# A decoder's second layer in six stages, its combine weights spread through memory, and the first layer's first norm moved

## What was changed

The second layer gets six stages in 16 + 5 rounds: Z, D, M (GELU feed-forward and the query of the cross-attention), N (the rest of the cross-attention), E (router and hidden units), F (weighting, second matmuls, norm and output). Inside a round the engines take the pieces in another order: TensorE begins with N's scores, then M's, E's and D's transposes, and F's second matmuls stand between the attention outputs of N and D. The selection matrix and its matmuls go. In their place E's turned weights are written to device memory (`cw_rows`), and four transfers read them back, each row on 32 partitions, into `cw_units`, 1 MB in all; VectorE multiplies the hidden units by it in place. The hidden units have two buffers. In the first layer the residual and the statistics of the first norm are worked out at the end of the round that makes the attention's output, not in the next round, and the maximum of the cross-attention's scores stands inside the second rotation. The diff, cut to its core:

```diff
-    second = [[Turn(t - lag) if 0 <= t - lag < TILES else None for lag in range(4)] for t in range(TILES + 3)]
+    second = [[Turn(t - lag) if 0 <= t - lag < TILES else None for lag in range(6)] for t in range(TILES + 5)]
...
     if C:
-        rstd(pool, k, b, s.var_ab, 2 * C.u + 2, s.rstd_ab)
         pool.wait_ge(s.x1_done, C.n)
         pool.tensor_tensor(b.x1b, b.x1, k.bv0[:, :], ALU.add).then_inc(s.x1b_done, 1)
...
     if B:
         rstd(pool, k, b, s.var_ab, 2 * B.u + 1, s.rstd_ab)
+        rstd(pool, k, b, s.var_ab, 2 * B.u + 2, s.rstd_ab)
...
-    def rotate(t, banks, ps, parts):
+    def rotate(t, banks, ps, parts, between=None):
         dve.wait_ge(ps, 2 * A.n)
         first, second = cut(banks[0][:, :], P), cut(banks[1][:, :], P)
         dve.tensor_tensor(cut(t[0], P), first, over(k.cosT0, 4), ALU.mult)
         dve.tensor_tensor(cut(t[2], P), second, over(k.sinT0, 4), ALU.mult).then_inc(parts, 1)
+        if between:
+            between()
         dve.tensor_tensor(cut(t[1], P), first, over(k.sinT0, 4), ALU.mult).then_inc(parts, 1)
         dve.tensor_tensor(cut(t[3], P), second, over(k.cosT0, 4), ALU.mult).then_inc(parts, 1)
...
     if B:
         shift_half(0)
-    if C:
-        link(dve.scalar_tensor_tensor(b.y, b.o[:, 0:P], b.mv[:, 0:1], k.gamma[:, :], ALU.subtract, ALU.mult))
-        dve.wait_ge(s.rstd_ab, 2 * C.u + 1)
-        link(dve.scalar_tensor_tensor(b.y, b.y, b.rstd, C.tile(k.x_all), ALU.mult, ALU.add))
-        ln_stats(dve, link, b, b.y, s.var_ab)
     if B:
         shift_half(1)
     if A:
         rotate(b.k, (b.a[3], b.a[2]), s.k_ps, s.k_parts)
-    if C:
+    def cross_max():
         dve.wait_ge(s.sB_ps, C.n)
...
     if A:
-        rotate(b.q, (b.a[0], b.a[1]), s.q_ps, s.q_parts)
+        rotate(b.q, (b.a[0], b.a[1]), s.q_ps, s.q_parts, cross_max if C else None)
+    elif C:
+        cross_max()
...
     if B:
         dve.wait_ge(s.o2_ps, B.n)
         ln_stats(dve, link, b, b.o[:, 0:P], s.var_ab)
+        link(dve.scalar_tensor_tensor(b.y, b.o[:, 0:P], b.mv[:, 0:1], k.gamma[:, :], ALU.subtract, ALU.mult))
+        dve.wait_ge(s.rstd_ab, 2 * B.u + 1)
+        link(dve.scalar_tensor_tensor(b.y, b.y, b.rstd, B.tile(k.x_all), ALU.mult, ALU.add))
+        ln_stats(dve, link, b, b.y, s.var_ab)
...
     late = [(k.w1_exp1.rearrange("p (e h) -> p e h", h=H1), A["L1_ffn_w1"].rearrange("e d h -> d e h")),
-            (cut(k.w2_exp1, D), A["L1_ffn_w2"].rearrange("(m e) h d -> (e h) m d", e=EPB)),
-            (k.sel, k.sel_table[:, 0:M1 * P])]
+            (cut(k.w2_exp1, D), A["L1_ffn_w2"].rearrange("(m e) h d -> (e h) m d", e=EPB))]
...
+    x.hid, x.x5T, x.cwT, x.cw2 = [c(2048) for _ in range(2)], c(D), c(P), c(2 * E1)
+    x.shid, x.x5b = [c(512) for _ in range(2)], [c(D) for _ in range(2)]
-    d.bank, n.bank, x.bank = k.bank[0][0:2], k.bank[0][2:4], k.bank[1]
+    d.bank, n.bank, x.wide = k.bank[0][0:2], k.bank[0][2:4], k.bank[1][0:2]
+    m.bank, x.bank = k.bank[1][2], k.bank[1][3]
...
-def second_sync(sp, k, s, E, out):
+def second_sync(sp, k, s, B, E, F, out):
+    x = B[4]
     if E:
-        sp.wait_ge(s.out_done, E.n)
-        sp.dma_start(out.rearrange("(t b) s d -> t (b s) d", b=2)[E.u], E.tile(k.out_all))\
+        sp.wait_ge(s.keptE, 2 * E.n)
+        if E.u:
+            sp.wait_ge(s.cw_in, 16 * EPB * E.u)
+        sp.dma_start(k.cw_rows.rearrange("e (m t) -> m e t", m=M1), x.cwT[0:E1, :]).then_inc(s.cw_out, 16)
+        sp.wait_ge(s.cw_out, 16 * E.n)
+        if F:
+            sp.wait_ge(s.g_done, 4 * F.n)
+        for e in range(EPB):
+            sp.dma_start(k.cw_units[e * H1:(e + 1) * H1, :], k.cw_rows[e].partition_broadcast(H1)).then_inc(s.cw_in, 16)
+    if F:
+        sp.wait_ge(s.out_done, F.n)
+        sp.dma_start(out.rearrange("(t b) s d -> t (b s) d", b=2)[F.u], F.tile(k.out_all))\
           .then_inc(k.stored, 16)
...
-    def unit_weights(first):
-
-
-        for m in range(4):
-            for half in range(2):
-                rows = slice(half * E1, (half + 1) * E1)
-                at = 4 * (first + half) + m
-                mm = pe.matmul(x.bank[1 + half][:, m * P:(m + 1) * P], k.sel[rows, at * P:(at + 1) * P],
-                               x.cwT[rows, :], start=True, stop=True)
-        mm.then_inc(s.cwx_ps, 1)
...
+    def outputs(b, between):
         for part in range(2):
...
                         mm = pe.matmul(b.bank[seq][32 * r:32 * r + 32, at], lhs[keys, cols],
                                        b.pT[keys, r * 2 * P + h * SEQ:r * 2 * P + (h + 1) * SEQ],
                                        start=(h == 0), stop=(h == 3))
+                if h % 2 and (part, h) != (1, 3):
+                    routed(*between[2 * part + h // 2])
         return mm
+    def wide(bank, weights, src, done):
+        for c in range(4):
+            w = slice(c * P, (c + 1) * P)
+            mm = pe.matmul(x.wide[bank][:, w], weights[:, w], src, start=True, stop=True)
+        mm.then_inc(done, 1)
+    def routed(first, last):
+        if F:
+            for c in range(first, last):
+                if c % 4 == 0:
+                    pe.wait_ge(s.g_done, 4 * F.u + c // 4 + 1)
+                w = slice(c * P, (c + 1) * P)
+                mm = pe.matmul(x.y, x.hid[F.u % 2][:, w], k.w2_exp1[:, w], start=False, stop=(c == M1 - 1))
+                if c == M1 - 1:
+                    mm.then_inc(k.y_ps, 1)
+    if N:
+        pe.wait_ge(s.qE_done, N.n)
+        if N.u:
+            pe.wait_ge(s.varN, N.u)
+        scores(n.bank, m.qE, cut(k.kE_all, 2 * P)[:, N.u, :], s.scoredN, N, False)
+    if M:
+        pe.wait_ge(s.h2_done, M.n)
...
+        pe.transpose(m.bank[:, 0:P], d.h2[M.u % 2], k.ident).then_inc(s.h2T_ps, 1)
+    if E:
+        pe.wait_ge(s.x5_done, E.n)
...
+        pe.transpose(x.bank[:, P:2 * P], n.x5[E.u % 2], k.ident).then_inc(s.turnedE, 1)
...
+    if E and E.u:
+        pe.wait_ge(s.hid_done, 4 * E.u)
+    if M:
+        pe.wait_ge(s.h2T_done, M.n)
+        wide(0, k.w_f1, m.hT, s.f1_ps)
     if E:
+        pe.wait_ge(s.keptE, 2 * E.u + 1)
+        if not E.u:
+            pe.wait_ge(k.late_loaded, 16 * 2)
+        wide(1, k.w1_exp1[:, 0:512], x.x5T, s.hid_ps)
...
+    if E:
+        pe.matmul(x.bank[:, 2 * P:2 * P + E1], x.x5T, k.w_router[:, :], start=True, stop=True).then_inc(s.rt_ps, 1)
+        if M:
+            pe.wait_ge(s.gelu_done, M.n)
+        wide(0, k.sw1_1, x.x5T, s.shid_ps)
...
     if D_:
         pe.wait_ge(s.v_done, D_.n)
         pe.wait_ge(s.roped, 2 * D_.n)
         scores(d.bank, d.q[0], d.k[0], s.scoredD, D_, True)
+    if F:
+        pe.wait_ge(s.keptE, 2 * F.n)
+        pe.wait_ge(s.shid_done, F.n)
+        if E:
+            pe.wait_ge(s.routed, 2 * E.u + 1)
+        elif F.u:
+            pe.wait_ge(s.varF, F.u)
+        pe.matmul(x.y, x.cwT[0:E1, :], k.b2_exp1[:, :], start=True, stop=False)
+        for c in range(4):
+            w = slice(c * P, (c + 1) * P)
+            pe.matmul(x.y, x.shid[F.u % 2][:, w], k.sw2_1[:, w], start=False, stop=False)
+    routed(0, 6)
+    if M:
+        pe.wait_ge(s.x4_done, M.n)
+        pe.transpose(m.bank[:, 2 * P:3 * P], m.x4, k.ident).then_inc(s.x4T_ps, 1)
+    if D_:
+        pe.wait_ge(s.expD, D_.n)
+        turn_probabilities(d, s.expD, s.pTD_ps)
+        outputs(n, ((6, 7), (7, 8), (8, 8))).then_inc(s.oN_ps, 1)
+    else:
+        routed(6, 8)
+    if D_:
+        pe.wait_ge(s.ownD, D_.n)
+        pe.wait_ge(s.pTD_done, 2 * D_.n)
+        outputs(d, ((8, 9), (9, 10), (10, 11))).then_inc(s.oD_ps, 1)
+    else:
+        routed(8, 11)
+    routed(11, 12)
+        pe.matmul(n.bank[0][:, 2 * P:3 * P], n.oT, k.wo1x, start=True, stop=True).then_inc(s.oN_ps, 1)
+    routed(12, 13)
+    if M:
+        pe.wait_ge(s.x4T_done, M.n)
+        pe.matmul(m.bank[:, 3 * P:], k.wq1, m.x4T, start=True, stop=True).then_inc(s.qE_ps, 1)
+    routed(13, 14)
+    if D_:
+        pe.wait_ge(s.oTD_done, D_.n)
+        pe.matmul(d.bank[0][:, 2 * P:3 * P], d.oT, k.w_o[:, :], start=True, stop=True).then_inc(s.oD_ps, 1)
+    routed(14, M1)
...
+    if E:
+        act.wait_ge(s.turnedE, 2 * E.n)
+        if E.u:
+            act.wait_ge(s.cw_out, 16 * E.u)
+        act.activation(x.cwT, m.bank[:, 0:P], ACT.Copy).then_inc(s.keptE, 1)
+def second_vector(dve, link, k, s, B, Z, D_, M, N, E, F):
+    z, d, m, n, x = B
+    def weighted(q):
+        if F:
+            dve.wait_ge(s.hid_done, 4 * F.u + q + 1)
+            dve.wait_ge(s.cw_in, 16 * EPB * F.n)
+            w = slice(q * 512, (q + 1) * 512)
+            hid = x.hid[F.u % 2][:, w]
+            dve.tensor_tensor(hid, hid, k.cw_units[:, w], ALU.mult).then_inc(s.g_done, 1)
...
+    if N:
+        w, mx, ins = biased(1)
+        link(ins)
+        dve.tensor_tensor(cut(w, SEQ), cut(w, SEQ), along(mx, SEQ), ALU.subtract).then_inc(s.shiftedN, 1)
+    weighted(0)
+    if M:
...
+    weighted(1)
     if D_:
...
+    weighted(2)
+    if M:
+        normed(dve, m, m.x4, m.y, s.rstdM, M.n).then_inc(s.x4_done, 1)
...
     if E:
...
```

(216 more changed lines are left out.)

273 lines of the change are left out of this document (86 added, 187 removed).

## The program it belongs to

```python
x = ln(x + attn0(x))            # 16 heads of 64, rope, relu(out @ W_o1) @ W_o2, normed again, gamma
x = ln(x + cross0(x, ctx))
x = ln(x + moe0(x))             # 16 experts, top 2, capacity 320, plus shared experts
x = ln(x + block1(x))           # ln1, 16 heads of 8, rope; ln2, GELU feed-forward
x = ln(x + cross1(x, ctx, ids)) # 16 heads of 8, additive bias from token ids
x = ln(x + moe1(x))             # below

def moe1(xf):                   # 64 experts of 32 hidden units, top 8, plus 2 shared
    probs = softmax(xf @ router_w + router_b)
    tw, ti = top_k(probs, 8); tw = tw / tw.sum(-1, keepdims=True)
    for e in range(64):
        cw = where(ti == e, tw, 0).sum(-1)
        routed += cw[:, None] * (silu(xf @ w1[e] + b1[e]) @ w2[e] + b2[e])
    return routed + sum(silu(xf @ sw1[s] + sb1[s]) @ sw2[s] + sb2[s] for s in range(2))
```

## Baseline

| of the kernel before | value |
|---|---|
| median time | 1127.91 us |
| the profiled execution, its span | 1131.47 us, 1129.5 us |
| TensorE busy (matmul) | 864.8 us, 77% |
| TensorE weight loads | 702.8 us, 62% |
| VectorE busy | 666.3 us, 59% |
| ScalarE busy | 470.2 us, 42% |
| GpSimd busy | 359.1 us, 32% |
| share of the chain that ended last | TensorE 45%, VectorE 22%, ScalarE 14%, issue 9%, GpSimd 7%, DMA 2% |

### Its profile

One profiled execution on the slowest core, in us unless ns is written; L12 is line 12 of the kernel. 1 busy time (PEld: TensorE's weight loads), 2 busy tenths in 40 slices (PEclk: granted clock), 3 DMA queues, 4 the chain that ended last, 5 costly groups with the idle time before them and its releaser, 6 DMA issues.

```text
span 1129.5 us, 29032 instructions
## 1 busy us (share of the span) xinstructions
PE 864.8 (77%) x12405; PEld 702.8 (62%) x12405; DVE 666.3 (59%) x1889; ACT 470.2 (42%) x1229; POOL 359.1 (32%) x455
## 2 busy tenths in 40 slices
PE   5888888888667752899267878878788877788886
PEld 4666666666543441566156767767677766677775
DVE  3777777676638868121345655666556676666543
ACT  1434343444321212333134546555535654554553
POOL 2435353444300056000333233443223443323220
PEclk9999999999858985899556989999989999989979
DMA  9900000000011004311600000000000000000000
GB/s 286 323 10 2 2 2 3 2 1 3 2 35 59 1 16 125 82 42 35 131 6 2 9 7 8 9 9 9 5 9 7 10 8 10 4 9 5 2 3 6
DMA packets 38659, 36.61 MB, mean 32 GB/s; under 512 B 3856, under 2 KB 32213, under 8 KB 38403
## 3 DMA queue, kind: packets, MB, share of 16 engines
q1 hardware_dynamic: 34600, 30.17, 9.4%
q0 software_dynamic: 2048, 2.78, 1.5%
q10 hardware_dynamic: 1882, 1.81, 0.5%
HBM read 27.72 MB, written 8.45 MB: 32 GB/s over the span
## 4 chain that ended last, share of the span: by engine, by line
PE 45%; DVE 22%; ACT 14%; issue 9%; POOL 7%; DMA 2%; ACTq 1%; SPq 0%; POOLq 0%; DVEq 0%
PE bank L1581 4%; PE bank L1559 4%; PE bank L1361 4%; ACT L762 3%; PE bank L651 3%; PE bank L658 3%; PE bank L1591 3%; PE bank L1566 3%; PE bank L1369 2%; PE bank L1601 2%; PE bank L1609 2%; POOL weights L1508 2%; DVE chain L851 2%; POOL weights L1494 2%; POOL weights L521 2%
## 5 line engine op out<-in xcount | busy, mean ns | idle before, releaser
L521 POOL TENSOR_TENSOR weights<-weights,table 128x1 f32<-128x1 f32 x96 | 53.3, 560 | 266.1 <-DVE weights L516 266.1
L1814 DVE RECIPROCAL weights<-bank 128x64 f32<-128x64 f32 x64 | 31.0, 526 | 110.0 <-PE bank L1581 110.0
L1732 ACT ACTIVATE work<-bank,vec 128x128 f32<-128x128 f32 x256 | 74.0, 393 | 27.8 <-PE bank L1591 27.0
L625 PE MATMUL bank<-work,early 128*128 128x128 f32 x512 | 69.7, 288 | 12.9 <-ACT work L779 7.9
L1609 PE MATMUL bank<-early,small 128*128 128x128 f32 x512 | 74.7, 293 | 1.3 <-issue 1.3
L625 PEld LDWEIGHTS bank<-work,early 128*128 128x128 f32 x512 | 62.2, 196 | 19.5 <-ACT work L779 7.7
L1591 PE MATMUL bank<-weights,early 128*128 128x128 f32 x512 | 73.0, 289 | 0.0
L1609 PEld LDWEIGHTS bank<-early,small 128*128 128x128 f32 x512 | 67.5, 206 | 3.2 <-issue 2.0
L1591 PEld LDWEIGHTS bank<-weights,early 128*128 128x128 f32 x512 | 66.4, 203 | 2.0 <-issue 0.2
L1476 POOL DMA_INDIRECT weights<-y_slots,idx x32 | 33.1, 1035 | 100.4 <-DMA y_slots<-early 92.9
L762 ACT ACT_TABLE_LOAD x50 | 64.2, 1283 | 0.9
(11 more groups left out here) (313 smaller groups left out, 2326.3 us busy)
## 6 DMA issues: line engine op xcount, KB each, us to landing
early<-in_itok_BxS SPq DMA_DIRECT2D x20, 256.0 KB, 6.0
weights<-in_L_ffn_ew SPq DMA_DIRECT2D x2, 2048.0 KB, 16.5
x_slots<-r_all SPq DMA_DIRECT2D x1, 2560.0 KB, 10.5
y_slots<-early SPq DMA_DIRECT2D x16, 128.0 KB, 1.8
early<-x_slots SPq DMA_DIRECT2D x2, 768.0 KB, 7.9
sw<-in_L_ffn_sw SPq DMA_DIRECT2D x4, 256.0 KB, 4.6
early<-in_sel SPq DMA_DIRECT2D x1, 1024.0 KB, 10.1
out<-x_all SPq DMA_DIRECT2D x16, 64.0 KB, 1.5
```

The costliest lines, as they stand in the source:

```text
L521: pool.tensor_tensor(b.rstd, b.ve, k.minus_half, ALU.pow).then_inc(rstd_ready, 1)
L625: mm = pe.matmul(bank[:, c * P:(c + 1) * P], head_halves(k, base, c, half), b.xT, start=True, stop=True)
L1732: ins = act.activation(x.hid[:, (4 * q + m) * P:(4 * q + m + 1) * P], bank[:, m * P:(m + 1) * P], ACT.Silu, bias=vec(k, "L1_ffn_b1", 4 * q ...
```

## Timing with the edit

Change in run time: -5.8%.

The kernel after takes 1061.24 us (median of four runs, 1057.82 to 1066.16) against 1127.45 us before: a ratio of 0.942, 95% interval 0.9372 to 0.9469, or 66 us less. The range of the prediction holds it; the forecast time of 1075 us was 14 us too high.

A forecast was written before the change was run, and what follows sets the result against it. TensorE was taken to set the second layer's pace: eleven full rounds at 27.6 us (304 us) plus ten at 22 (220 us), against some 590 us before, save 66 us; part taken back gives 1075 us, range 1040 to 1112.

The forecast's parts named there:

- 2.6 us less TensorE work: Second layer: removing the selection matmuls that expand the combine weights, 41.8 us over 16 tiles, saves TensorE 2.6 us a round.
- the waits that it named: TensorE idle, two second-layer rounds: layer norm 3.2 us, GELU 2.6, rope sums 1.8, exponentials 0.8, issue 4.0; 6.2 a round.
- the new path costs little: Second layer: write 1.8 us, spread 10.1, 12 from round end; VectorE needs weights about 10 into the next, TensorE 17.
- The forecast's way to the slower side: Second layer: VectorE stands at spread weights some 8 us each round, rounds stay near 33, 1150 us; slower 0.09.
- The sum: Second layer: 26.2 - 2.6 + 4 = 27.6 us a full round; eleven are 304 us, ten others 220; 66 us go.
- handover: Second layer, full rounds: 2 us left for handover between rounds, beside 2 us of issue.
- The ten filling and draining rounds: Second layer, rounds that are not full: estimated at 22 us each, 220 us.
- some microseconds at most: First layer: gains some microseconds at most; VectorE takes on one more reciprocal-root wait, 8.6 us in thirteen rounds before.
- waits for ropes: First layer: TensorE waits 1.1 us at a time for ropes.
- taken back for the wait at the weights: Second layer: part of the 66 us gain given up in case VectorE stands at the spread weights, giving 1075 us.

## Afterwards

### Why the prediction was right, and where it was wrong

**The main cause was seen, but given too small a part.** The kernel is 66 us faster mainly because the six stages, in their new order, took idle time away from TensorE. The prediction took 66 us from the second layer: a full round of 32.9 us was to fall to 27.6, half of it by 2.6 us less TensorE work (the selection matmuls), half by 2.7 us less idle time (6.7 to 4; the waits that it named added up to 6.2). The round fell to 28.2 us. With the transfers out and the selection matmuls kept on TensorE, the six-stage kernel took 1068.84 us, 42.8 us below the kernel with the first layer's norm moved and nothing else (1111.59 us). Of the rest, 14.7 us came from that norm and some 8 from the swap below. In eleven full rounds of that six-stage run TensorE's idle time was 21.2 us, against 70.4 before, and its busy time was not lower but 6.5 us higher. In the kernel as changed idle time is 2.4 us a round, against 6.4 before: other tiles' matmuls now stand between request and use, so that the waits for GELU, rope sums and exponentials are gone and the one for the norm is down. How much the added stages, the order and the second buffers each brought was not separated.

**The swap of matmuls for transfers brought little.** Without transfers, the selection matmuls cost 29.6 us (1068.84 against 1039.28); without the matmuls, the transfers cost some 22 us (1061.24 against 1039.28). So the swap is worth some 8 us. That the new path costs little was the step that failed. The prediction allowed it 12 us from the end of a round, put VectorE's need at 10 us into the next and TensorE's at 17, and so went by TensorE; by its own figures the data come too late for VectorE, which works in order. The length was bounded well: in the round shown here the write starts at 806.73 us and the spread lands at 816.17, 9.4 us against the 12 allowed. The chain of the kernel after, the columns start, us, what:

```profile
806.43 0.29 ACT weights L1818
...
806.73 1.79 DMA cw_rows<-weights
...
808.54 0.30 SPq L1497
...
809.81 6.37 DMA early<-cw_rows
...
816.27 0.06 DVE work L1830
```

VectorE comes to the multiplication as the data land, so a full round has hardly any slack there; and when GELU and self-attention have run out of tiles, VectorE comes to it before the data have landed. VectorE then stands at the transfers for 23.3 us in four rounds. With the transfers kept and nothing waiting for them the kernel took 1039.66 us, and the part behind the last full round 97.7 instead of 114.2 us, so it is the wait and not the traffic. The forecast's way to the slower side was this very wait, 8 us in every round; waits of that length came only in the last ones (3.3 to 8.0 us).

**TensorE's busy time was mis-sized.** The sum let it fall by 2.6 us a round; it fell by 1.1 us, from 26.9 to 25.8, at a granted clock that rose from 0.95 to 0.97. The selection matmuls' 28.3 us in eleven rounds did go, but the routed experts' second matmuls took 13.4 us more (52.54 to 65.92) and the narrow ones of the attention outputs 8.0 us more (33.93 to 41.89). The new order puts matmuls of 128 rows and columns between groups of narrow ones (64 rows, 32 columns). In the kernel after, a pair of them there takes 0.42 us on the chain, and twelve of their instructions in a row 1.34 us, 0.22 us a pair:

```profile
848.76 1.34 PE bank L1617 x12
...
852.28 0.43 PE bank L1598 x29
852.72 0.42 PE bank L1617 x2
853.13 0.39 PE bank L1598 x32
```

With them behind the narrow ones the kernel took 1049.63 us, 8 to 12 us less than as changed, and TensorE's busy time was 2.4 us a round below that of the kernel before, near the forecast 2.6. The Trainium skill, page "TensorEngine Tiling (Array Packing)", section Key Properties, says that changing the tiling mode drains TensorE. This run fits that, with 1.5 us a round of these matmuls' busy time that went when the switches went; that it was a drain and nothing else is not shown. The page "Perfetto Trace Analysis" of the Trainium skill, section Identifying the Most-Contended Engine, judges how near TensorE is to its limit by the arithmetic done and by weight loads, not by matmul busy time. The trace agrees in part: weight loads fell by 2.0 us a round (260.94 to 239.02 us in eleven), close to the 2.2 us (23.80 us in eleven) that the selection matmuls' own loads took before. But the price of the new order stands in matmul busy time: with the routed matmuls behind the narrow ones, the round fell by 0.8 us, matmul busy time by 1.3 and weight loads by 0.4.

**Idle time was set too high.** The sum left 4 us a round, 2 of them for handover; 2.4 us remained. With busy time set too low by 2.2 us (23.6 against 25.8), the round came out only 0.6 us too short. The ten filling and draining rounds, an estimate of 22 us each, took 228 us in all, 22.8 each.

**The first layer was wrong in size.** It was to gain some microseconds at most, judged by TensorE's waits of 1.1 us there, and it gained 15.5 us. With the norm's closing alone moved, the kernel took 1111.59 us against 1126.24. The prediction read those waits as waits for ropes. They are waits for the softmax: L636 turns the probabilities, and GpSimd's L607 multiplies them by the reciprocal sums, so they end the very chain on which the norm's instructions stood. TensorE waited at the same line for VectorE's half of that division too: 7.1 us in all from 100 to 320 us before, and 1.2 us with the norm moved, over the same number of rounds. The price was on VectorE: before, five small instructions of the norm, 1.4 us from 208.80 to 210.2 us, stood between the two halves of the score shift, on the chain; the softmax waited behind them:

```profile
205.37 2.07 PE bank L651 x128
...
207.46 0.70 DVE chain L851
...
208.80 0.35 DVE chain L858
...
209.56 0.31 DVE chain L514
...
210.26 0.61 DVE chain L851
```

After, they run while TensorE still works on those scores, in 1.47 us that VectorE had stood idle, with a new wait of 0.48 us for the reciprocal root; a round fell from 18.4 to 17.2 us. The maximum put inside the rotation gave nothing by itself (1129.25 us).

**That the sum met the measured 66 us was luck.** The sum gave 66 us less, all of it from the second layer; 13 us were taken back for the wait at the weights, to 1075 us. In the profiled executions the second layer gave 52.2 us, 14 short of that: 6 in the eleven full rounds (310 us against 304) and 8 in the filling and draining ones (228 against 220), which hold most of the wait at the transfers. The first layer's 15.5 us, not in the sum, made up for it.

### What to carry to other kernels

Price a waiting time by what runs during it: an instruction that stands between two halves of a critical step costs its full length, and the same instruction in the wait ahead of them costs little. Adding a stage pays when the pacing engine waits for short round trips; a memory detour that replaces its matmuls needs slack in the short rounds at the end too, not only in the full ones. Before filling gaps between narrow matmuls with matmuls of another tile shape, measure what the switch costs.

### What the runs showed of the hardware

A 32 KB write to memory, four issues of 0.3 to 0.4 us and a 1 MB spread took 9.4 us from first start to last landing in the round shown. 1 MB of such traffic a round slowed no engine that shows: 1039.66 us with it and 1039.28 without, and in eleven full rounds 301.5 against 300.4 us. Full-size matmuls between narrow ones took about 0.2 us more a pair on the chain, and putting them there cost 8 to 12 us in all. TensorE's granted clock, as a mean over full rounds, was 0.95 before, 0.97 after and 0.99 in the run whose transfers nothing waits for, as its idle time fell from 6.4 to 2.4 and 2.1 us a round. So a part of the busy time that fell with the waiting is clock: of the 0.8 us that the wait costs in a full round, 0.5 us is busy time of the same instructions and 0.3 us idle time. VectorE's own rows name only 2.1 us of waiting for the transfers in eleven rounds.
